# Scaling q half a step behind its sums, and w_down's loads and first transposes moved forward, in the front stage of a two-layer kernel

### Which function is being tuned?

```python
def mp_normalize(x, axis):
    red = int(np.prod([x.shape[a] for a in axis])) if isinstance(axis, (list, tuple)) else x.shape[axis]
    w = jnp.sqrt(jnp.sum(jnp.square(x.astype(jnp.float32)), axis=axis, keepdims=True))
    w = EPS + w / np.sqrt(red)
    return x / w.astype(x.dtype)
...
    q = mp_normalize(q, axis=(3,))
    k = mp_normalize(k, axis=(3,))
    scores = jnp.einsum('bnsh,bnsk->bnhk', q, k / np.sqrt(S))
    attn = jax.nn.softmax(scores, axis=3)
    o = jnp.einsum('bnhk,bnsk->bnsh', attn, v)
...
# FFN of layer 0; g = silu(...)
    gate = fp4_linear(x, w_gate)
    y = fp4_linear(x, w_up)
    h = jax.nn.silu(gate) * y
    return fp4_linear(h, w_down)
...
xn = _layernorm(x, axis=-1)
s = _L0_attn_ref(xn, ...)
g = _silu(_L0_ffn_ref(xn, ...))
x = x + s * g
```

### What was edited?

The third buffer for q takes the place of the second one for the normalised x. VectorE scales tile j-1 and j in a step in place of j and j+1, and the scores follow. The wait for the last conversion stores moves from the end of the front's load queue to the load of the transposed gate weights. The transposes of w_down's first chunk move from behind the 16th product to the last step.

```diff
@@ -269,8 +269,8 @@
     p0_x2 = [m(4 * D).bitcast(F32) for _ in range(3)]
     p0_sq = m(4 * D).bitcast(F32)
     m = Take(mem, 32768)
-    p0_qf = [m(2 * D).bitcast(F32) for _ in range(2)]
-    p0_xnb = [m(2 * D), m(2 * D)]
+    p0_qf = [m(2 * D).bitcast(F32) for _ in range(3)]
+    p0_xnb = m(2 * D)
     p0_xT = [m(D), m(D)]
     cv_b = [m(D), m(D)]
     p0_kh = [m(D) for _ in range(3)]
@@ -524,7 +524,7 @@
             return mp_wb[n % 4], mp_w, n + 1
         if kind == "o":
             return cv_b[i % 2], cv_w, EC + i + 1
-        return p0_xnb[i // 2 % 2][:, D * (i % 2):D * (i % 2) + D], ln_bf, i + 1
+        return p0_xnb[:, D * (i % 2):D * (i % 2) + D], ln_bf, i + 1
 
     def blocks_pe(e, ps, x, n):
         for b in range(n):
@@ -796,11 +796,11 @@
 
     def ln_xn_act(e, p):
         e.wait_ge(ln_rs, p + 1)
-        if p >= 2:
-            e.wait_ge(tr_ps, TRN["x", 2 * p - 3] + 1)
         for h in range(2):
             t, xv = 2 * p + h, p0_x2[p % 3][:, D * h:D * h + D]
-            e.activation(p0_xnb[p % 2][:, D * h:D * h + D], xv, AF.Identity,
+            if p >= 1:
+                e.wait_ge(tr_ps, TRN["x", t - 2] + 1)
+            e.activation(p0_xnb[:, D * h:D * h + D], xv, AF.Identity,
                          bias=ln_nb[:, t:t + 1], scale=ln_r[:, t:t + 1]).then_inc(ln_bf, 1)
 
 
@@ -815,11 +815,11 @@
             sq = e.activation(p0_sq[:, 512 * n:512 * n + 512], pb[n], AF.Square)
             if n == 3:
                 sq.then_inc(p0_sqd, 1)
-            if n == 0 and j >= 2:
-                e.wait_ge(p0_hat, j - 1)
+            if n == 0 and j >= 3:
+                e.wait_ge(p0_hat, j - 2)
             if n == 2 and j >= 3:
                 e.wait_ge(p0_scd, j - 2)
-            e.activation((p0_qf[j % 2] if n < 2 else p0_kh[j % 3])[:, cs], pb[n],
+            e.activation((p0_qf[j % 3] if n < 2 else p0_kh[j % 3])[:, cs], pb[n],
                          AF.Copy).then_inc(p0_ev, 1)
 
     def qk_sum_dve(e, j):
@@ -851,7 +851,7 @@
         e.wait_ge(p0_ev, 4 * j + 2)
         if j >= 3:
             e.wait_ge(p0_scd, j - 2)
-        e.tensor_tensor(grp(p0_qh[j % 3], HD), grp(p0_qf[j % 2], HD), rep(p0_rr, NH, HD),
+        e.tensor_tensor(grp(p0_qh[j % 3], HD), grp(p0_qf[j % 3], HD), rep(p0_rr, NH, HD),
                         ALU.mult).then_inc(p0_hat, 1)
 
 
@@ -884,8 +884,6 @@
                 side_sp(e, SIDE_AT[k + 2])
             if 0 <= k < NP - 4:
                 x_sp(e, k + 3)
-        for z in range(2):
-            e.wait_ge(cv_st[z], 16 * 20)
 
     def p0_dve(e):
         side_dve(e, 0)
@@ -909,13 +907,16 @@
             side_dve(e, SIDE_AT[k], 0, 9)
             if 0 <= k and k + 1 < NP:
                 ln_rs_dve(e, k + 1)
-            q_hat_dve(e, j)
+            q_hat_dve(e, j - 1)
             qk_sum_dve(e, j + 1)
             if k == NP:
                 sm_mul_dve(e, 0)
             else:
                 side_dve(e, SIDE_AT[k], 9, 18)
-            q_hat_dve(e, j + 1)
+            q_hat_dve(e, j)
+            if k == NP:
+                side_dve(e, SIDE_AT[k], 9, 12)
+                q_hat_dve(e, j + 1)
             if k == 10:
                 sm_max_dve(e, 0)
             if k == 12:
@@ -935,8 +936,6 @@
             qk_evac_act(e, j + 1)
             if 0 <= j + 3 < NT:
                 tr_act(e, "x", j + 3)
-            if k == 9:
-                sm_ev_act(e, 0)
             if k == 11:
                 sm_exp_act(e, 0)
             if k < NP:
@@ -951,11 +950,14 @@
             if 3 <= k < 7:
                 tr_act(e, "o", j - 4)
                 tr_act(e, "o", j - 3)
+            if k == 9:
+                sm_ev_act(e, 0)
             qk_rt_act(e, j + 1)
             qk_evac_act(e, j + 2)
             if k + 1 < NP:
                 tr_act(e, "x", j + 4)
             if k == NP:
+                d_tr_act(e, 0)
                 for n in range(16):
                     m_act(e, n)
             if k < NP:
@@ -1005,7 +1007,9 @@
             j = 2 * k
             if 0 <= j < NT:
                 qk_pe(e, j)
-            scores_pe(e, j - 2)
+            scores_pe(e, j - 3)
+            if k == NP:
+                d_tr_pe(e, 0)
             if SIDE_AT[k] < 22:
                 side_tr(tr_pe, e, SIDE_AT[k])
             if 3 <= k < 7:
@@ -1018,7 +1022,9 @@
             if k == NP:
                 for n in range(16):
                     m_pe(e, n)
-            scores_pe(e, j - 1)
+            scores_pe(e, j - 2)
+            if k == NP:
+                scores_pe(e, j - 1)
             if k + 1 < NP:
                 tr_pe(e, "x", j + 3)
 
@@ -1126,10 +1132,10 @@
             e.activation(m_T[bl][i][:, cs], pb[n % 2], AF.Copy, scale=RS2).then_inc(m_ev, 1)
 
 
-    D_AFTER = {15: (0, 1), 23: (2,), 31: (3,), 47: (4,), 55: (5,)}
+    D_AFTER = {15: (1,), 23: (2,), 31: (3,), 47: (4,), 55: (5,)}
 
     def sm_dve(e):
-        side_dve(e, 24, 9, 18)
+        side_dve(e, 24, 12, 18)
         sm_max_dve(e, 1)
         side_dve(e, 25, 0, 9)
         sm_sum_dve(e, 1)
@@ -1198,6 +1204,8 @@
                     for z in range(2):
                         e.wait_ge(w4_st[z], slot((20, 42)[i] + z))
                     e.wait_ge(m_ps, 64)
+                    for z in range(2):
+                        e.wait_ge(cv_st[z], 16 * 20)
                 cs = slice(2 * I_FFN * q, 2 * I_FFN * q + 2 * I_FFN)
                 e.dma_start(out=(w_g, w_u)[i][:, cs], in_=(wgT_d, wuT_d)[i][:, cs]).then_inc(wT_in[i], 16)
 
```

### What does the profiler show before the change?

How to read it: one execution, slowest core, us unless ns; L and a number is a source line. 1 busy time by engine, 2 the same in 40 slices (tenths; PEclk the granted TensorE clock), 3 DMA queues, 4 the chain that set the end, 5 groups by cost and what they waited for, 6 DMA issues and landing times.

```text
span 3232.1 us, 49087 instructions; the slowest of 8 cores (3203.9 to 3232.1 us)
## 1 busy us (share of the span) xinstructions
PE 2739.7 (85%) x15310; PEld 1219.6 (38%) x15310; DVE 2075.7 (64%) x3155; ACT 1771.1 (55%) x2388; POOL 313.3 (10%) x544
## 2 busy tenths in 40 slices
PE   2378667667668899999999998899999999999996
PEld 1234333223233444444444444333333333333332
DVE  7887777869998777877778777443342326434323
ACT  5688768543222244444444444246676764567784
POOL 0000111000110000000000000221111112111100
PEclk9687777778888999999999999999999999999998
DMA  7445466355755112122121223645555536654564
GB/s 230 146 153 166 158 217 210 105 168 198 283 197 184 33 60 75 56 76 71 64 76 56 76 69 118 197 124 139 136 136 149 129 99 186 199 132 123 150 174 147
DMA packets 328930, 441.62 MB, mean 137 GB/s; under 512 B 216156, under 2 KB 226396, under 8 KB 326502
## 3 DMA queue, kind: packets, MB, share of 16 engines
q1 hardware_dynamic: 282918, 284.82, 31.3%
q0 software_dynamic: 45760, 153.65, 13.4%
HBM read 284.78 MB, written 153.62 MB: 136 GB/s over the span
## 4 chain that ended last, share of the span: by engine, by line
PE 56%; issue 20%; DVE 11%; ACT 6%; DMA 5%; SPq 0%; DVEq 0%; ACTq 0%; POOL 0%; POOLq 0%
PE ps_o L1811 9%; PE ps_u L1408 8%; PE ps_o L1415 8%; PE ps_s L1430 7%; PE ps_u L1632 6%; PE ps_u L1647 6%; PE ps_s L1793 6%; DVE mem L440 3%; PE ps_u L1889 3%; PE ps_s L531 2%; DMA mem<-x_in 2%; DVE mem L438 1%; DVE mem L420 1%; ACT mem L1823 1%; DVE front_small L829 1%
## 5 line engine op out<-in xcount | busy, mean ns | idle before, releaser
L1823 ACT ACTIVATE mem<-ps_s,front_small 128x1024 bf16<-128x1024 f32 (+3 forms) x640 | 591.8, 991 | 285.1 <-PE ps_s L1793 282.7
L531 PE MATMUL ps_s<-identb_sb,mem 128*128 128x128 bf16 x1776 | 170.0, 252 | 245.0 <-DVE mem L440 154.8
L1408 PE MATMUL ps_u<-mem 128*128 128x512 bf16 (+1 forms) x1536 | 340.5, 365 | 1.5 <-ACT mem L1245 1.5
L1430 PE MATMUL ps_s<-mem 128*128 128x512 bf16 x1408 | 340.2, 385 | 0.0
L1415 PE MATMUL ps_o<-mem 128*128 128x512 bf16 (+1 forms) x1536 | 337.6, 363 | 2.8 <-DVE mem L1545 2.8
L1507 ACT ACTIVATE mem<-ps_u 128x512 f32<-128x512 f32 x192 | 107.7, 562 | 381.2 <-PE ps_u L1408 239.4
L1632 PE MATMUL ps_u<-mem 128*128 128x512 bf16 x1024 | 244.2, 386 | 11.4 <-DVE mem L1659 11.3
L1545 DVE TENSOR_TENSOR mem<-mem,ps_o 128x512 f32<-128x512 f32 x192 | 123.1, 642 | 201.4 <-PE ps_o L1415 120.4
L1811 PE MATMUL ps_o<-mem 128*64 128x512 bf16 (+3 forms) x1280 | 239.6, 370 | 14.7 <-DVE mem L1853 6.9
L531 PEld LDWEIGHTS ps_s<-identb_sb,mem 128*128 128x128 bf16 x1776 | 135.9, 113 | 298.7 <-issue 282.1
L420 DVE TENSOR_REDUCE mem<-mem 128x64 f32<-128x1024 f32 (+1 forms) x156 | 214.8, 1418 | 41.2 <-DMA mem<-w_down 25.5
(11 more groups left out here) (176 smaller groups left out, 3875.3 us busy)
## 6 DMA issues: line engine op xcount, KB each, us to landing
mem<-x_in SPq DMA_DIRECT2D x64, 512.0 KB, 4.2
mem<-x_in SPq DMA_DIRECT2D x16, 1024.0 KB, 10.2
s_tm<-mem POOLq DMA_DIRECT2D x32, 512.0 KB, 8.0
mem<-s_tm SPq DMA_DIRECT2D x32, 512.0 KB, 5.6
x<-mem POOLq DMA_DIRECT2D x32, 512.0 KB, 7.3
g<-mem POOLq DMA_DIRECT2D x32, 512.0 KB, 3.3
mem<-x SPq DMA_DIRECT2D x32, 512.0 KB, 5.8
mem<-g SPq DMA_DIRECT2D x32, 512.0 KB, 6.8
```

The costliest lines, as they stand in the source:

```text
L531: mm = e.transpose(ps[:, 128 * b:128 * b + 128], x[:, 128 * b:128 * b + 128], identb)
L1408: mm = e.matmul(grp(pb[n % 2][:, 0:nw], 128), xT[:, 128 * ec:128 * ec + 128], gu_cols(w_g, ec, si), start=(ec == 0), stop=(ec == EC - 1))
L1430: mm = e.matmul(grp(pb[4 + half], 128), f_hT[d % 2][:, 128 * ic:128 * ic + 128], w_d.rearrange("p (c i r) -> p c i r", i=IC, r=128)[:, 4 * ...
L1823: e.activation(grp(PT[t % 3], 512)[:, :, 0:w], grp(ps_s[t % 2], 512)[:, :, 0:w], AF.Exp, bias=b_sh[:, 8 * C + p:8 * C + p + 1], scale=0.12 ...
```

### How long did it take before?

| | before |
|---|---|
| time, median of 3 | 3239.43 us (3231.13 to 3245.49) |
| profiled execution, its own time | 3233.6 us |
| its span (slowest core) | 3232.1 us |
| PE busy | 2739.7 us (85%) |
| DVE busy | 2075.7 us (64%) |
| ACT busy | 1771.1 us (55%) |

### What was expected?

VectorE, busy almost without a gap behind the front until the gate and up products, was taken as the bound, so its front gains stand: 26 us kept plus 4 of the steps, less 3, is 27, giving 3212 us, range 3199 to 3226.

### What happened to the run time?

The edit saved 0.68% of the run time.

The kernel after took 3214.04 us (median; 3234.55 us before). The ratio is 0.9932, with a 95% interval of 0.9909 to 0.9955: about 22 us faster. The profiled execution's slowest core spans 3211.7 us, against 3232.1.

The account below looks back on a forecast made before the run.

Parts of the forecast that it names:

- a gain of 27 us: Whole kernel: 26 us kept at the front's end plus 4 us of the steps, less 3 us for a late w_down load.
- Faster by over 0.5%: Whole kernel: outcome given chance 0.78, against 0.18 for within 0.5% and 0.04 for slower by over 0.5%.
- the 71.3 us of waiting for square roots: VectorE before scaling q: this wait goes, but little is gained, as the next sum needs ScalarE's square; about 4 us.
- 0.3 us for each of 13 waits: Front steps: each next sum of squares can come 0.3 us earlier, not 5; about 4 us over 13 waits.
- VectorE's two waits there: End of the front: waits of 11.7 us for w_down's first transposes and 25.5 us for its load fall, 37.2 together.
- 11 us for the softmax's exponential: Behind the row maxima: VectorE, done at 645.7, newly waits about 11 us for the exponential, taken to end at 657.
- 3 us for the load of the fifth chunk: End of the front: 3 us taken off in case w_down's next load, still behind the x loads, comes late.
- the prediction's 23 us at this place (26 less 3): End of the front: 26 us kept of 37 after the exponential's new wait, less 3 us for a late w_down load.
- The way to the other side: Later scores and k buffers hold ScalarE 3 us in each of 16 steps, and loads collide; 48 lost against 26, 3261 us.
- The other half of that way: Load queue: later loads of w_down collide with those of x; part of the 48 us lost, no size of its own.

### Why the prediction held, and where its terms were off

**The whole.** 3212 us was predicted, 3214.04 measured; a gain of 27 us was predicted from 3239, and the ratio gives 22. That the two times lie only 2 us apart is luck: with two more executions the kernel before came down to 3234.55 us, about as much as the gain was put too high. Faster by over 0.5% was right by the measured ratio (0.9932), though the end of its interval (0.9955) falls short of it. The gain lies where it was said to lie, behind the steps; the sum was some 5 us too high.

**The main cause.** The FFN's down weight w_down is quantised by VectorE in eight chunks, the last of them behind the attention's steps, and from its fourth chunk to the FFN VectorE is on the path that sets the end. Before, it stood for 25.5 us at the fourth chunk's load, because the single load queue waited for the last stores of converted layer 1 weights first. With that wait moved alone, the kernel's ratio was 0.9962 (0.9946 to 0.9979) and the end of the front (from the last step's first sum of squares to the start of w_down's fifth chunk, mean of the cores) 13.8 us shorter; with the first transposes of w_down moved forward as well, 18.4 us shorter (85.7 to 67.3 us); the full change has 17.9. All of this arrives at the end: behind it, the 307 us to the first gate product changed by less than 0.1 us and the 2227 us from there to the end by 1.2.

**The scaling of q brings next to nothing.** The prediction said that the 71.3 us of waiting for square roots are no gain, since each step's next sum of squares begins only when ScalarE's squares are there. That held: VectorE now waits 74.6 us for the squares instead, and with this part alone the ratio was 0.9993 (0.9976 to 1.001). In the step read, ScalarE comes to its squares only behind the copies of a weight that VectorE has quantised and TensorE transposed, and the scaling of q is not in that chain. The size was off: 0.3 us for each of 13 waits, 4 us in all, was counted. It is about 0.1 us in each of six pairs and 1.2 us in the first, 1.9 over seven steps, and 1.2 us of that are given back in the last step, which holds three scalings now in place of two.

**The end of the front: right mechanism, term too large.** The prediction took away VectorE's two waits there, 11.7 us for the first transposes of w_down and 25.5 us for the load of its fourth chunk, and put in 11 us for the softmax's exponential and 3 us for the load of the fifth chunk. The 37.2 us fell as said, and the exponential did become a new wait, of 9.7 us. The load measured 5.0 us on core 1, and of the new waits it is the one that ends last (VectorE goes on at 672.18 us, behind the exponential at 655.10). Left out were 1.9 us for ScalarE's copy of the scores ahead of the maxima, and 2.2 us for the third scaling of q, which the last step now holds (623.63 to 625.82). On core 1: 37.2 - 9.7 - 5.0 - 1.9 - 2.2 = 18.4 us, and the end of the front shrank by 87.1 - 68.7 = 18.4. So the prediction's 23 us at this place (26 less 3) should have been 18; that is its step that missed.

**The way to the other side.** The prediction named scores that come later and hold ScalarE through the buffers of k, at 3 us a step. The wait is real but smaller and costs nothing that shows. ScalarE's waits on core 1 before, 196 to 364 us:

```profile
ACT mem L558 <- PE ps_s L531: 13.8, 6, 5.1
ACT front_small L835 <- DVE front_small L829: 7.1, 6, 1.5
ACT mem L815 <- PE ps_o L973: 3.6, 7, 0.6
```

and after:

```profile
ACT mem L822 <- PE ps_s L988: 7.9, 5, 1.6
ACT mem L558 <- PE ps_s L531: 7.5, 6, 4.7
ACT front_small L835 <- DVE front_small L829: 6.0, 6, 1.0
```

1.6 us at most are lost at the copy of k (L822), behind the scores (L988), and the wait for TensorE's transposes (L531) shrank by 6.3 us in the same steps. All of ScalarE's waits there are 24.5 us before and 24.6 after, and the steps did not become longer. The other half of that way, loads of w_down that collide with those of x, is in the kernel before already: on core 1 the fifth chunk's load took 18.3 us from issue to landing before and 16.8 after.

**Where the rest of the 37 us of removed waits went.** Three limits stand close behind each other. The exponential, behind four conversions that wait for their stores, takes 9.7 us. With the exponential put ahead of them, the wait for the fifth chunk's load grew from 5.0 to 14.3 us on core 1 and the end of the front did not move (67.8 to 68.5 us). With that load issued ahead of the x loads too it fell to 53.8 us, but now TensorE's first products of the next loop were not ready (7.0 us of waiting, with 1.8 us for the next load), and 9.5 us came back before the FFN.

### What carries over to other kernels?

A long total of waiting is worth only the distance between the wait's end and the next thing that must be there anyway; read that distance off the timeline in one step: here 71 us of waiting turned out to be worth 0.1 us a step. A removed wait can be replaced by the next one, so go on counting with the times at which the next two or three releasers are ready, on each engine, before booking the gain. In a single load queue look at each wait for what stands behind it, not for what it protects: moving this one to a transfer that needs it later let a load leave 64 us earlier.

### What did the runs show of the hardware?

Waits in a row do not count in full: 25.5 and 11.7 us of removed waiting gave 13.8 and 2.8 us when removed one at a time, and 18.4 us together. A load of 1408 KB issued with two x and two transposed-x loads just ahead of it and as many behind landed 16.8 us after its issue (13.3 to 17.2 us over the cores); the same load issued ahead of them landed after 5.8 us on the same core (5.8 to 7.6 us). The table load ahead of the exponential on ScalarE took 1.28 us in the profile, which agrees with the roughly 1283 ns that the Trainium skill states for it (ScalarE: Activation LUTs, What ACT_TABLE_LOAD costs). Five steps that hang on x loads took 151.2 to 158.1 us over the profiled executions of eight kernels, as much of a spread as all of what was in dispute about q; marks at the borders of stages, averaged over the cores, told parts of 1 to 2 us apart where the times could not.
